# A four-layer graph network on one core: the first layer's dense counts in two int16 ranges, up to chunk 1300

### What does this kernel compute?

```python
edge_index = jnp.stack([src, dst])
# first layer
head = entity_emb[edge_index[0]]; tail = entity_emb[edge_index[1]]
head_rel = jnp.concatenate([head, relation_emb[edge_type]], axis=-1)
att_scores = jax.nn.sigmoid(head_rel @ att_w + att_b)
aggr_emb = jax.ops.segment_sum(att_scores * tail, edge_index[0], num_segments=12500)
x = layernorm(x + jnp.tanh(aggr_emb @ W_w.T + W_b))
# second: segment_sum(x[src], dst) @ W.T + b, x where the degree is 0
# third, fourth: segment_sum(x[src] * weight[:, None], dst)
```

### What was edited?

- Dense counting covers chunks 0 to 1299 instead of 0 to 1199. The groups that scatter become 365 instead of 385.
- The range of counts, one of float32 before, becomes two of int16 used in turn, in the same memory. Each count is kept with 4096 added, so that its 16 bits are turned as a bf16 pattern; ScalarE subtracts 4096 as it converts to float32.
- The counts of a block lie in three PSUM banks used in turn, one for each edge type, and not in two pairs of banks. Each type has an add of its own on VectorE. The turned zones and the key sums have one bank each instead of two.
- A new list deals the work out: the zones of a range that is complete are spread between the blocks of the next, and `parts_of` interleaves them within a group. The order within a group on TensorE and ScalarE changes accordingly.

Its core:

```diff
@@ -59,7 +59,9 @@
 BR = 10
 PSD = 4
 FZ = 14
-C0 = 1200
+C0 = 1300
+NONE = 4096
+NONES = NONE * 65537
 G00 = C0 // GC
 NT0 = NG - G00
 MSGS = 2
@@ -177,8 +183,18 @@
 
 
 NU = -(-T // 4)
-BLOCK0_END, ZONE0_END = slots(SEG_OF0, [0.13 * k * d + 0.24 * d for (_, k), d in zip(BLOCKS[:NB0], ROWS_OF)],
-                              1.3, NU, NT0, 8)
+BLOCK0_END, ZONE0_END = paired_slots([k * (0.25 + 0.05 * d) + 0.2 * d + 0.3 for (_, k), d in zip(BLOCKS[:NB0], ROWS_OF)],
+                                     1.0, NU, NT0, 8)
+assert all(sum(k for _, k in BLOCKS[a:z]) * P + NONE < 32640 for a, z in zip(SEGS0, SEGS0[1:]))
+
+
+def parts_of(n):
+
+    blocks, units = range(BLOCK0_END[n], BLOCK0_END[n + 1]), range(ZONE0_END[n], ZONE0_END[n + 1])
+    steps = max(len(units), 1)
+    for i in range(steps):
+        yield (blocks[i * len(blocks) // steps:(i + 1) * len(blocks) // steps], units[i] if units else None,
+               units[i + 1] if i + 1 < len(units) else None)
 
 
 def gathered(l, n):
@@ -372,16 +390,17 @@
         kd_q, nslo_q, wd_q, src_q, dst_q, wt_q = ([mem[:, at + p * n:at + (p + 1) * n] for p in range(2)] for n, at in (
             [(QD, LISTS_AT + 2 * k * QD) for k in range(3)] + [(QT * GC, LISTS_AT + 6 * QD + 2 * k * QT * GC) for k in range(3)]))
         assert LISTS_AT + 6 * (QD + QT * GC) <= AR + 2 * CQ * P + 4 * C
-        win = big[:, 0:2 * WD * T]
+        win = [big[:, p * WD * T:(p + 1) * WD * T] for p in range(2)]
         stage = [big[:, 2 * CQ * P + p * NTAB * BN:2 * CQ * P + (p + 1) * NTAB * BN] for p in range(2)]
 
         ps = ctx.enter_context(nc.psum_tensor("ps", [P, 4096], F32))
         BK = 512
         ps_bt = ps[0:WD, 0:GE]
-        ps_m = ps[:, 2 * BK:2 * BK + GC * F]
-        ps_pair = [ps[:, (3 + 2 * p) * BK:(5 + 2 * p) * BK] for p in range(2)]
-        ps_tr0 = [ps[:, (3 + p) * BK:(4 + p) * BK] for p in range(2)]
-        ps_s = [ps[:, (5 + p) * BK:(6 + p) * BK] for p in range(2)]
+        ps_m = ps[:, GE:GE + GC * F]
+        ps_s = ps[:, 2 * BK:3 * BK]
+        ps_tr0 = ps[:, 3 * BK:3 * BK + BK // 2]
+        HALVES = 3
+        ps_half = [ps[:, (4 + p) * BK:(5 + p) * BK] for p in range(HALVES)]
         ps_d = [ps[:, k * BK:k * BK + DT] for k in range(PSD)]
         ps_d2 = [ps[:, 2 * p * BK:2 * (p + 1) * BK].rearrange("p (h c) -> p h c", h=2)[:, :, 0:DX // 2] for p in range(2)]
         ps_w = [ps[:, (4 + p) * BK:(4 + p) * BK + 2 * WD] for p in range(2)]
@@ -509,7 +528,7 @@
                     eng.wait_ge(tr_done, b + 1)
                     copy(columns(lists[a][1][:, :])[:, t:t + n, :], ps_tr(b)[:, 0:n, :]).then_inc(ev[which], 1)
 
-        win_x = win.rearrange("p (s x) -> p s x", s=T)
+        win_x = [w.bitcast(BF16).rearrange("p (s x) -> p s x", s=T) for w in win]
 
         @block.sync
         def _(sp):
@@ -853,27 +872,35 @@
                 if u >= 2:
                     act.wait_ge(s_sum, u - 1)
                 w = min(4, T - u % NU * 4) * P
-                act.copy(at_sb[u % 2][:, 0:w], ps_tr0[u % 2][:, 0:w]).then_inc(at_done, 1)
+                act.activation(at_sb[u % 2][:, 0:w], ps_tr0.bitcast(I16)[:, 0:w], ACT.Identity,
+                               bias=nones[:, 0:1]).then_inc(at_done, 1)
 
             def clear0(u):
-                i = u % NU * 4
-                at = win[:, i * P:min(i + 4, T) * P]
-                act.copy(at, zero_c[:, :].to_broadcast([P, at.shape[1]])).then_inc(cleared0, 1)
+                s_, i = u // NU, u % NU * 4
+                at = win[s_ % 2][:, i * WD:min(i + 4, T) * WD]
+                act.copy(at, nones[:, 1:2].to_broadcast([P, at.shape[1]])).then_inc(cleared0, 1)
 
             code = 0
             for n in range(NT0):
-                act.wait_ge(bt_done, n + 1)
-                if n:
-                    act.wait_ge(m_done, n)
-                kw = rows_of((G00 + n) * GC)
-                act.copy(bts[0:kw, :], ps_bt[0:kw, :]).then_inc(bts_done, 1)
-                for u in range(ZONE0_END[n], ZONE0_END[n + 1]):
-                    turned(u)
-                    clear0(u)
                 if n == 2:
                     act.wait_ge(codes_done, 1)
                     for k in range(NTAB):
                         act.wait_ge(scat[k], 16)
+                if ZONE0_END[n + 1] > ZONE0_END[n]:
+                    turned(ZONE0_END[n])
+                    clear0(ZONE0_END[n])
+                for i, (blocks, u, after) in enumerate(parts_of(n)):
+                    if n >= 2:
+                        code = codes_up_to(code, blocks[-1] if blocks else BLOCK0_END[n])
+                    if i == 0:
+                        act.wait_ge(bt_done, n + 1)
+                        if n:
+                            act.wait_ge(m_done, n)
+                        kw = rows_of((G00 + n) * GC)
+                        act.copy(bts[0:kw, :], ps_bt[0:kw, :]).then_inc(bts_done, 1)
+                    if after is not None:
+                        turned(after)
+                        clear0(after)
                 if n >= 2:
                     code = codes_up_to(code, BLOCK0_END[n + 1])
                 act.wait_ge(m_done, n + 1)
@@ -999,31 +1026,30 @@
 
             def block_sums0(b):
                 c, parts = BLOCKS[b]
-                s_ = SEG_OF0[b]
                 pe.wait_ge(lo0_done, c // GC + 1)
                 pe.wait_ge(blk0_done, b + 1)
-                if b >= 2:
-                    pe.wait_ge(d0_add, b - 1)
-                if s_:
-                    pe.wait_ge(s_add, NU * s_)
                 w = ROWS_OF[b] * T
-                for k in range(parts):
-                    r = (c + k) % BR
-                    for t in range(2):
+                for t in range(2):
+                    h = 2 * b + t
+                    if h >= HALVES:
+                        pe.wait_ge(d0_add, h - HALVES + 1)
+                    for k in range(parts):
+                        r = (c + k) % BR
                         q = (r * 2 + t) * P
-                        last = pe.matmul(ps_pair[b % 2][:, t * BK:t * BK + w], lo0[:, q:q + P],
+                        last = pe.matmul(ps_half[h % HALVES][:, 0:w], lo0[:, q:q + P],
                                          blk0[:, r * DT:r * DT + w], start=(k == 0), stop=(k == parts - 1),
                                          skip_group_check=True)
-                last.then_inc(blk0_sum, 1)
+                    last.then_inc(blk0_sum, 1)
 
             def turn(u):
                 s_, i = u // NU, u % NU
                 if i == 0:
-                    pe.wait_ge(d0_add, SEGS0[s_ + 1])
-                if u >= 2:
-                    pe.wait_ge(at_done, u - 1)
+                    pe.wait_ge(d0_add, 2 * SEGS0[s_ + 1])
+                if u:
+                    pe.wait_ge(at_done, u)
                 for k in range(min(4, T - 4 * i)):
-                    last = pe.transpose(ps_tr0[u % 2][:, k * P:(k + 1) * P], win_x[:, 4 * i + k, :], ident[:, :])
+                    last = pe.transpose(ps_tr0.bitcast(BF16)[:, k * P:(k + 1) * P], win_x[s_ % 2][:, 4 * i + k, :],
+                                        ident_b[:, :])
                 last.then_inc(at_ps, 1)
 
             def key_sums(u):
@@ -1031,32 +1057,36 @@
                 pe.wait_ge(at_done, u + 1)
                 if i == 0:
                     pe.wait_ge(xb_in[s_ % 2], (s_ // 2 + 1) * 32)
-                if u >= 2:
-                    pe.wait_ge(s_add, u - 1)
+                if u:
+                    pe.wait_ge(s_add, u)
                 w = min(4, T - 4 * i) * P
-                pe.matmul(ps_s[u % 2][:, 0:w], xb[s_ % 2], at_sb[u % 2][:, 0:w], start=True, stop=True).then_inc(s_sum, 1)
-
-            for n in range(NT0):
+                pe.matmul(ps_s[:, 0:w], xb[s_ % 2], at_sb[u % 2][:, 0:w], start=True, stop=True).then_inc(s_sum, 1)
+
+            def place_keys(n):
                 kw = rows_of((G00 + n) * GC)
                 pe.wait_ge(same_done, n + 1)
                 if n:
-                    pe.wait_ge(bts_done, n)
+                    pe.wait_ge(msg_done, n)
                 for k in range(GC):
                     p = n % 2 * GC + k
                     last = pe.matmul(ps_bt[0:kw, k * P:(k + 1) * P], oh[:, p * WD:p * WD + kw], same[:, p * P:(p + 1) * P],
                                      start=True, stop=True)
                 last.then_inc(bt_done, 1)
-                for u in range(ZONE0_END[n], ZONE0_END[n + 1]):
-                    turn(u)
-                    if u > ZONE0_END[n]:
-                        key_sums(u - 1)
+
+            for n in range(NT0):
+                kw = rows_of((G00 + n) * GC)
                 if ZONE0_END[n + 1] > ZONE0_END[n]:
-                    key_sums(ZONE0_END[n + 1] - 1)
-                for b in range(BLOCK0_END[n], BLOCK0_END[n + 1]):
-                    block_sums0(b)
+                    turn(ZONE0_END[n])
+                for i, (blocks, u, after) in enumerate(parts_of(n)):
+                    for b in blocks:
+                        block_sums0(b)
```

(84 more changed lines are left out.)

### Where does the old version spend its time?

The page is one execution under the profiler, slowest core; times in us unless marked ns, Lnnn a source line. Parts: engine busy times, 40 slices in busy tenths (PEclk is TensorE's granted clock), DMA queues, the critical chain, the costliest instruction groups (busy, mean ns, idle before and its releaser), DMA issues. The chain is left out here.

```text
span 11645.4 us, 155715 instructions
## 1 busy us (share of the span) xinstructions
PE 8829.3 (76%) x43289; PEld 6204.9 (53%) x43290; DVE 8077.5 (69%) x21294; ACT 6175.3 (53%) x13915; POOL 7735.8 (66%) x6869
## 2 busy tenths in 40 slices
PE   3778888888888345666666677888888677888888
PEld 2444444445445334555555556655567556655567
DVE  7777777777776465555555677777776777777776
ACT  3656665556555254444333476655554676655543
POOL 4677788888888666666666456666665556666664
PEclk6567677777777556777777688899998788999998
DMA  6333333333333411111111111111111111111111
GB/s 144 31 46 35 35 37 37 38 37 38 38 38 38 90 24 24 24 24 24 24 23 22 30 25 23 24 25 25 25 23 21 33 23 24 25 24 25 25 23 28
DMA packets 635471, 385.98 MB, mean 33 GB/s; under 512 B 444354, under 2 KB 551156, under 8 KB 633361
## 3 DMA queue, kind: packets, MB, share of 16 engines
q0 software_dynamic: 437376, 242.62, 17.5%
q1 hardware_dynamic: 193436, 130.00, 4.3%
q10 hardware_dynamic: 3814, 3.37, 0.1%
HBM read 271.32 MB, written 104.16 MB: 32 GB/s over the span
## 5 line engine op out<-in xcount | busy, mean ns | idle before, releaser
L809 POOL DMA_INDIRECT mem<-xt,mem x4875 | 4618.7, 947 | 2844.2 <-issue 1273.3
L1156 PE MATMUL ps<-mem 128*128 128x294 f32 (+7 forms) x6750 | 2672.7, 496 | 1316.0 <-DVE mem L1726 750.0
L730 POOL DMA_INDIRECT table<-mem,idx x1925 | 3002.6, 1560 | 808.6 <-issue 540.0
L1726 DVE TENSOR_TENSOR mem<-mem,ps 128x294 f32 (+4 forms) x4416 | 2394.5, 542 | 1649.9 <-remote 1023.1
L951 ACT ACTIVATE mem<-iota_f,mem 128x128 f32<-128x128 f32 x4500 | 1413.7, 390 | 2537.1 <-remote 1075.0
L1156 PEld LDWEIGHTS ps<-mem 128*128 128x128 f32 (+1 forms) x6750 | 1173.1, 193 | 1981.1 <-issue 1723.0
L1709 DVE TENSOR_SCALAR mem<-ps,mem 128x294 f32<-128x294 int16 (+7 forms) x4050 | 2056.8, 510 | 0.0
L930 ACT COPY mem<-zero_c 128x564 f32<-128x564 f32 (+1 forms) x1428 | 994.3, 732 | 884.7 <-remote 503.8
L1174 PEld LDWEIGHTS ps<-mem,xs 128*128 128x128 f32 x6664 | 1206.0, 202 | 330.3 <-issue 219.4
L1174 PE MATMUL ps<-mem,xs 128*128 128x188 f32 x6664 | 1315.7, 338 | 51.2 <-issue 46.3
L1469 DVE TENSOR_TENSOR mem<-mem,ps 128x588 f32 (+3 forms) x1172 | 1055.6, 901 | 224.6 <-PE ps L1014 105.8
(11 more groups left out here) (184 smaller groups left out, 8926.1 us busy)
## 6 DMA issues: line engine op xcount, KB each, us to landing
mem<-xt,mem POOLq DMA_INDIRECT x4875
mem<-key_rows SPq DMA_DIRECT2D x385, 160.0 KB
table<-mem,idx POOLq DMA_INDIRECT x1925
table<-mem POOLq DMA_DIRECT2D x3, 6304.0 KB
mem<-table SPq DMA_DIRECT2D x42, 448.0 KB, 5.2
xt<-xs SPq DMA_DIRECT2D x9, 896.0 KB
w_d<-mem SPq DMA_DIRECT2D x2, 1562.5 KB, 12.4
mem<-in_x_dram SPq DMA_DIRECT2D x185, 12.0 KB
```

Of the source, the lines that this page charges most:

```text
L730: pool.indirect_dma_start(out=tables[i % NTAB][:, :], out_offset=bass.IndirectOffsetOnAxis(ap=idx[:, i % (IDXS * GC):i % (IDXS * GC) + 1], ...
L809: pool.indirect_dma_start(out=gbuf[:, o:o + F], out_offset=None, in_=xt[l][:, :], in_offset=bass.IndirectOffsetOnAxis(ap=src_q[q % 2].bitc ...
L1156: last = pe.matmul(ps_d[b % PSD][:, 0:w], lo_l[:, r * P:(r + 1) * P], blk_l[:, r * DT:r * DT + w], start=(k == 0), stop=(k == parts - 1))
L1726: ins = v.tensor_tensor(at, at, new, ALU.add)
```

### How fast was the old version?

| | |
|---|---|
| time, median of 2 | 10325.76 us (10321.97 to 10329.54) |
| span of the profiled execution | 11645.4 us |
| PE busy | 8829.3 us (76%) |
| DVE busy | 8077.5 us (69%) |
| ACT busy | 6175.3 us (53%) |
| POOL busy | 7735.8 us (66%) |
| mean granted TensorE clock | 0.785 |
| L730 indirect scatters (first layer) | 1925, 3002.6 us busy |

### What happened to the run time?

Change in run time: +3.7%.

The change made the kernel slower: 10701.79 us (median of 2, 10697.09 to 10706.49) against 10325.76 us, a ratio of 1.0366, 95% interval [1.0336, 1.0396].

What follows compares the result with a forecast made beforehand. The prediction took GpSimd's scatters to bound the first layer: 10325.76 us less 165 for scatters saved, plus 45 for groups still held up by VectorE or key sums, about 10205 us, 8 times in 10 between 10110 and 10380.

Steps and rivals of the forecast that it cites:

- VectorE was busy 74% and has room, up to 89%, and TensorE does not set the end: First layer, 1000 to 3900 us profiled: VectorE gains about 265 us, reaching 2405 of 2714 us, below GpSimd's pace; TensorE's transposes become cheaper.
- GpSimd sets the pace, and 100 scatters fewer save 165 us: First layer: at 1.86 us per scatter, 100 fewer save 186 us of profiled span, about 165 us of kernel time.
- the prediction put the ranges at 34 and six more: First layer's dense counting: some six ranges beyond 34 bring 150 more key adds, 102 us, on VectorE.
- A pair of half adds is 1.08 us: VectorE's count adds: one half about 0.54 us, a pair 1.08 us; about 843 pairs take 910 us instead of 737.
- The scaling by 0.887: Profiled span to kernel time: 10325.76/11645.4 turns the 186 us saved on scatters into about 165 us.
- The other side: First layer: if VectorE can't follow GpSimd, the 165 us are lost and 100 to 200 us added, about 10450 us; no chance of its own.

### Why was the prediction wrong?

**The main cause.** The first layer's dense work had no slack to grow into. The kernel before, with nothing changed but chunks 1200 to 1299 counted densely too, took 10548.4 us in place of 10316.6 us. Those 232 us are the largest single part of the 376 us; on top of the new structure the same 100 chunks cost about 194 us. The rest is the structure (two int16 ranges, single-type banks, the interleaved order): with chunks only up to 1200 it took 10508.0 us, 191 us over the kernel before. The two together, 423 us, are near the 376 us measured.

**"VectorE was busy 74% and has room, up to 89%, and TensorE does not set the end": this step failed.** It read an average over two kinds of groups. While zones were turned, TensorE was busy 41.8 of 42.5 us and VectorE waited for it; while blocks were counted, VectorE was busy 32.8 of 34.5 us. Over the whole stretch from 1000 to 3900 us TensorE was busy 97% in the groups with zones only and VectorE 90% in those with blocks only. One of them was close to full in either kind, and the two kinds together ran just at GpSimd's pace. With 100 chunks and five ranges more on 20 groups fewer, three zone groups took 36.9 us and three block groups 29.5 us, where GpSimd needs 27.7 us for 15 scatters of 1.85 us. GpSimd's waits for messages in 1000 to 3900 us rose from 54 to 432 us by this alone. The Trainium skill, in "Perfetto Trace Analysis", section "Optimization Strategy", speaks of kernels with several regimes, in which the most-contended engine changes, and says that interleaving them may help. The traces agree with the first half (98% of TensorE, then 95% of VectorE). For the second, the interleaved order did cut VectorE's waits for key sums from 547 to 331 us, but the change as a whole cost more, and the order was not run alone.

**"GpSimd sets the pace, and 100 scatters fewer save 165 us": right for the kernel before, not for the one after.** The scatters still cost 1.55 us each with gaps of 0.3 us, and 100 are gone, but nothing of it reaches the end. GpSimd waited 534 us in that stretch for messages that TensorE sums at the end of each group, so the pace went over to TensorE and VectorE, 11.0 us for a group and not 9.3. A small miss beside it: the prediction put the ranges at 34 and six more, and they went from 35 to 40.

**"A pair of half adds is 1.08 us": mis-sized.** It took 2 x 0.686 = 1.37 us by duration and 1043.2/833.5 = 1.25 us by busy time. The estimate came from float32 adds, and for these it was right: in the kernel before with its add cut in two, a pair took 801.4/769.5 = 1.04 us of busy time. In all of the first layer the adds took 1495 us of VectorE's time where they had taken 1056, for 1272 blocks and not 1172. Cutting the add in two cost 78 us in the kernel before, a second register instruction of 57 ns for each block included. The slow places in the int16 range cost about 140 us: with every offset rounded down to a multiple of 16 the change took 10560.1 us in place of 10701.8.

**What the prediction did not price: the offsets that VectorE reads into registers.** They are not busy time. With the adds all fast in both, fixed offsets in place of registers made the changed kernel some 230 us faster (10326.2 us in place of 10560.1; in both the counts land at wrong nodes). So VectorE's queue held the first layer up while it was busy only 77 to 80%. The kernel before has nearly as many loads, 147 against 159; the change doubled the register instructions for each block.

**What was not in the sum: the sync queue.** Once for each range, a load of 64 rows of `x` waits for the key sums of the range before last, and the key rows of the next group stand behind it. With one range at a time those sums were long done; with two in turn they are not, and VectorE waited 121 us for key rows in 1000 to 3900 us, 6 us before. With this load moved some groups back the kernel took 10580.5 us, 114 to 121 us less, and the wait was 0.6 us.

**The scaling by 0.887 was wrong.** The profiled execution of before was stretched only behind the first layer. Within the first layer, the last scatter moved by 378 us in the trace and the time by 376 us, one to one.

**The other side was named, but too small.** "VectorE can't follow, about 10450 us" has the right direction, and it fell 250 us short, with neither the stalls of the queue nor the slow adds in it. It also named one engine, where the traces show two that take turns in holding GpSimd up.

Not settled: the parts measured one by one, 78 us for the split, 140 for the slow places and 114 to 121 for the queue, come to more than the structure cost, 144 us (376 less 232) to 191 us. Either they overlap, or the cheaper transposes, the cheaper clears and the interleaved order gave something back; none of these was run alone. Nor is it settled what the single banks for turned zones and key sums cost. TensorE waited 256 us for the bank of key sums in that stretch, but no kernel with a second bank was run, and part of this wait is VectorE's longer work.

### What carries over to other kernels?

Before work is moved from the engine that sets the pace to one that seems to have idle time, cut the trace at the borders of the phases: an engine that is busy 74% in the mean may be full in one phase and waiting for a full one in the other. Where several loads share a queue, look at what each of them waits for when the buffering changes. Count what an engine's queue does beside its busy time: loads of registers don't show as busy, and here they were worth 230 us. And when an element type is narrowed in a range that is addressed in runs of a few elements at any offset, measure the add at odd offsets and not only at the first one.

### What did the runs show of the hardware?

For a given number of columns, the duration of a half add goes with its offset. Worked out from the input's `dst`, each block's offset in its range against the duration of its first half add in the changed kernel, medians in ns, by the offset's remainder modulo 8 int16 elements (16 bytes):

```
remainder        0     1     2     3     4     5     6     7
runs of 2      347   606   350   613   352   615   351  1027
runs of 3      609   616   610   612   609   610   804   800
runs of 4      555   615   554   615   555  1054   557  1049
runs of 5      659   660   659   659   811   836   836   807
```

A run is slow where it crosses a 16-byte line. Runs of 2 and 4 are also slower at odd offsets that fit, 606 to 615 against about 350 ns and 615 against 555. One kind is an exception: runs of 4 from remainder 6 cross the line and stay fast. In the kernel before, adds in float32 runs of 3 took 0.77 us (medians) where the runs fit in 16 bytes and 0.97 us where they did not; runs of 4, which fit from one place in four only, took 0.97 us there and 0.99 to 1.05 elsewhere. The Trainium skill, in "SBUF — State Buffer", section "Specifications (TRN2)", gives 16-byte cachelines, where an access that crosses to a new line pays. The trace agrees for runs of 3 (804 against 609 ns), and not for int16 runs of 4 from remainder 6.

Reading eight offsets into VectorE's registers took 1.83 us of its queue. This is not counted as busy and shows as "issue" idle time: the adds of the changed kernel had 153 us of it, those of the kernel with fixed offsets and no such loads none. A register instruction before an add took 57 ns.

TensorE's granted clock was 0.94 in groups that only turn zones and 0.51 in groups that only count blocks, in the kernel before (1000 to 3900 us). With the two kinds interleaved in the changed kernel it was 0.84 to 0.85 in 2000 to 3000 us, against 0.75 before.
